# Layernorm, feed-forward, attention, feed-forward on 8 cores: the f32 stores of x1 and of the output move from POOL's queue to SP's queue

## The chip, the cores and the metric

The kernel runs on the eight NeuronCores of one Trainium2 chip. Each core works on 2 of the 16 sequences by itself; nothing passes between cores. The metric is the device time in microseconds of the slowest core. Engines are named as in the profile: PE is TensorE (matmuls), PEld its weight loads, DVE is VectorE, ACT ScalarE, POOL GpSimd, SP SyncE, which computes nothing here and issues most of the DMAs. q1 is the DMA queue that SP feeds, q0 the one that POOL feeds.

## The reference

```python
# x: (16, 2048, 1024) f32, FFN weights int32 in -127..127, HIDDEN 3072, 16 heads of 64
def ffn(x, w_gate, w_up, w_down):            # weights are scaled by 1/127
    gate = einsum('bsd,hd->bsh', x, wg); up = einsum('bsd,hd->bsh', x, wu)
    return einsum('bsh,dh->bsd', silu(gate) * up, wd)
def attn(x, Wq, bq, Wk, bk, Wv, bv):         # softmax(q k^T / 8) v per head, no output projection
x = x + 0.5 * ffn(layernorm(x))              # x1
x = x + attn(layernorm(x) * ln_g + ln_b)     # x2
x = x + 0.5 * ffn(layernorm(x))              # output, the same FFN weights
```

## The kernel before

**Stages and units.** A core's two sequences (s = 0, 1) pass through units (make_units, L116). An F unit is the feed-forward of 1024 rows (the first two units) or of 512 rows (the other twelve), a Q unit the q, k and v projections of 512 rows. The order is: two F units of 1024 rows (s 0), four Q units (s 0), four F units (s 1), four Q units (s 1), four F units (s 0, second feed-forward), four F units (s 1, second feed-forward). Attention is a second stream of 512 steps per sequence (scores, exp, values), woven in between the ticks of the third and the fifth group of four. The F units that run under it are called shared; they use other PSUM banks. The last four F units stand alone. The prediction calls these four A, B, C and D: they start at about 2517, 2645, 2772 and 2899 us.

**An F unit.** First the gate and up part ("gu"): 24 steps at 512 rows, each 8 matmuls for gate and 8 for up, with weights from a slab. A slab is a pair of 512 KB loads (wgs and wus, slab_load at L673) for two steps at 512 rows; there are 12 in a unit and two slots. Then the down part ("dn"): output pieces of 256 rows by 256 columns of f32 from 48 matmuls each. A unit of 512 rows has 8 pieces, one of 1024 rows 16. The pieces take the down weights in four quarters (wds, 1536 KB, two slots, load_quarter at L695): pieces 0 and 1 use quarter 0, pieces 2 and 3 quarter 1, 4 and 5 quarter 2, 6 and 7 quarter 3 at 512 rows; the prediction's "q3" is the load of quarter 3. DVE evicts each piece (residual, L580): it adds the scaled PSUM to the residual in rb, in place. rb has four slots of 256 KB, so piece R + 4 loads its residual (load_residual, L707) into the slot that piece R's store has left.

**Order of the work.** Every engine runs the same list of ticks (Unit.ticks, L89: 16 for a gu step, 24 for a piece), written out by hand at build time, with each operation at a fixed tick (i, k). An engine's queue is in order: whatever waits on a semaphore holds everything after it on that engine. In ffn_sp (L679) a piece i has at k = 1 load_quarter for every second piece (waits until TensorE is through with the slot) and load_residual of piece i + 2 (waits for the landing of the store of piece i - 2), at k = 5 x_load for the layernorm of the unit after the next one (waits for ln_norm on DVE). C and D have no such x loads, as no unit follows. Attention's loads on SP (load_q, load_xacc) stand between the ticks. In ffn_pool (L801) a piece has at k = 1 the store of piece i - 1 (waits for DVE's residual), at k = 4 in the first unit the store of converted weights, and at k = 5 ln_rstd, two tiny operations of the next unit's layernorm. The last piece is stored at k = 23. POOL also adds the attention output to x1 and stores it as x2 (add_outputs, L1233).

Of the kernel before, what the change touches and what calls it, by code (L numbers as in the profile page):

```python
# [115 lines left out]
def make_units():  # L116
# [6 lines left out]
    units += [Unit("F", 1, g, 512 * g, ffn=1) for g in range(4)]  # L123
    t = j = J = Q = R = 0
    for u in units:
# [10 lines left out]
N_R = UNITS[-1].R0 + UNITS[-1].nd  # L136
# [30 lines left out]
def build_program():  # L167
# [67 lines left out]
    rb = at("rb", 20480, 4 * 512, F32)  # L235
# [56 lines left out]
    s_do = sem("s_do")  # L292
    d_r = sems("d_r", 4)
    d_ro = sems("d_ro", 4)
# [43 lines left out]
    def target(u):  # L338
        return x1s[u.s].ap() if u.ffn == 0 else out_d.ap()[u.s]
# [100 lines left out]
    def int_slot(c):  # L440


        return 2 if c < 6 else (c - 6) % 3
# [235 lines left out]
    def ffn_sp(e, u, pv, nx):  # L679
        G = u.G  # L680
        src = x_d.ap()[u.s] if u.ffn == 0 else x2s[u.s].ap()

        def next_slab(c):

            J = u.J0 + c
            if (u.from_int and c < 12) or (c == 12 and (nx is None or nx.kind == "Q")):
                return
            if c >= 2:
                e.wait_ge(s_u, u.j0 + 2 * u.nth * (c - 1))
            if J == 12:  # L690
                for q in range(4):
                    e.wait_ge(d_wb[q], 16 * 6)
            slab_load(e, J)

        def load_quarter(c):  # L695
            Q = u.Q0 + c
            if (u.from_int and c < 4) or (c == 4 and (nx is None or nx.kind == "Q")):
                return
            if c >= 2:
                e.wait_ge(s_dn, u.R0 + u.tp * (c - 1))  # L700
            if Q == 4:
                e.wait_ge(d_wb[4], 16 * 6)
                e.wait_ge(d_wb[5], 16 * 6)
            e.dma_start(wds[:, (Q % 2) * 6144:(Q % 2 + 1) * 6144],
                        wdT.ap()[Q % 4]).then_inc(d_wd[Q % 2], 16)

        def load_residual(d):  # L707
            R = u.R0 + d
            sl = R % 4
            oq, tp = d // u.tp, d % u.tp  # L710
            if R >= 4:
                e.wait_ge(d_ro[sl], 16 * (R // 4))
            r0 = u.row + tp * 256
            if u.ffn == 1 and d == 0:
                await_x2(e, u.s, u.row)
            e.dma_start(rb[:, sl * 512:(sl + 1) * 512].rearrange("p (a t) -> p a t", a=2),
                        src[r0:r0 + 256, oq * 256:(oq + 1) * 256].rearrange(
                            "(a p) t -> p a t", p=128)).then_inc(d_r[sl], 16)

        def load_int_gu(J):  # L720
            if J >= 12:
                return
            for w, srcw in ((0, wg_d), (1, wu_d)):
                after(e, s_cv[w], J)
                e.dma_start(wint[:, w * 2048:(w + 1) * 2048], srcw.ap()[J]).then_inc(d_wi[w], 16)

        def load_int_dn(c):
            if c >= 12:
                return
            w = int_slot(c)  # L730
            if c in (6, 7):
                e.wait_ge(s_cv[w], 12)
            else:
                after(e, s_cv[2], c if c < 6 else c - 2)
            e.dma_start(wint[:, w * 2048:(w + 1) * 2048],
                        wd_d.ap()[c // 3][:, (c % 3) * 2048:(c % 3 + 1) * 2048]
                        ).then_inc(d_wi[w], 16)

        for what, i, k in u.ticks():
            if what == "pro":  # L740
                if i == 0 and k == 0:
                    for l in range(4):
                        x_load(e, u.t0 + l)
                    load_int_gu(0)
                    e.dma_start(gch[:], g_d.ap()).then_inc(d_cst, 16)
                    e.dma_start(bch[:], b_d.ap()).then_inc(d_cst, 16)
                    e.dma_start(bqk[:, 0:8], bq_d.ap()).then_inc(d_cst, 16)
                    e.dma_start(bqk[:, 8:16], bk_d.ap()).then_inc(d_cst, 16)
                if k == 3 and 1 <= i <= 4:
                    x_load(e, u.t0 + i + 3)  # L750
                if i == 5 and k == 4:
                    load_int_gu(1)
                    load_int_dn(0)
            elif what == "gu":
                c = i // (2 * u.nth)
                if i % (2 * u.nth) == 0 and k == 1:
                    next_slab(c + 1)
                if i == 2 and k == 0 and pv is not None and pv.kind == "Q":
                    e.wait_ge(s_v, 32 * (pv.s + 1))
                    load_quarter(0)  # L760
                if i == u.nu - 6 and k == 0:
                    load_residual(0)
                    load_residual(1)
                if u.G == 1024 and k == 8 and 8 <= i < 12:
                    x_load(e, u.t0 + i)
                if u.from_int and k == 4 and (i == 2 or (i % 4 == 0 and i > 0)):
                    load_int_gu(c + 2)
                    if c % 2 == 1 and c < 11:
                        load_int_dn(c // 2 + 1)
                    if c == 10:  # L770
                        load_int_dn(6)
                        load_int_dn(7)
                    if c == 11:
                        load_int_dn(8)
                if u.s == 0 and u.ffn == 0 and u.g == 2 and k == 8 and i >= 36:
                    if i == 36:
                        e.wait_ge(d_w, 16 * 12)
                    m = i - 36
                    e.dma_start(w16.ap()[m], w3[:, m * 2048:(m + 1) * 2048]).then_inc(d_w16, 16)
                if u.chain and i == 1 and k == 8:  # L780
                    attention_sp_begin(e, 1 - u.s)
            elif what == "dn":
                if k == 1:
                    if i % u.tp == 0:
                        load_quarter(i // u.tp + 1)
                    if i + 2 < u.nd:
                        load_residual(i + 2)
                if u.from_int and k == 3:
                    if u.tp <= i < u.tp + 3:
                        load_int_dn(9 + i - u.tp)  # L790
                if nx is not None and nx.kind == "Q" and i == 0 and k == 2:
                    if nx.s == 0:
                        e.wait_ge(d_w16, 16 * 12)
                    e.wait_ge(s_u, u.j0 + u.nu)
                    for c in range(4):
                        projection_load(e, nx, c)
                if nx is not None and k == 5 and 1 <= i <= 4:
                    x_load(e, nx.t0 + i + 3)
            yield

    def ffn_pool(e, u, pv, nx):  # L801
        dst = target(u)

        def store(d):
            R = u.R0 + d
            sl = R % 4
            oq, tp = d // u.tp, d % u.tp
            r0 = u.row + tp * 256
            e.wait_ge(s_do, R + 1)
            e.dma_start(dst[r0:r0 + 256, oq * 256:(oq + 1) * 256].rearrange(  # L810
                "(a p) t -> p a t", p=128),
                rb[:, sl * 512:(sl + 1) * 512].rearrange("p (a t) -> p a t", a=2)
            ).then_inc(d_ro[sl], 16)

        def store_gu(J):
            for w, (buf, d) in enumerate(((wgs, wgT), (wus, wuT))):
                e.wait_ge(s_cv[w], J + 1)
# [10 lines left out]
        for what, i, k in u.ticks():  # L828
# [5 lines left out]
            elif what == "gu":  # L834
# [8 lines left out]
                if u.s == 0 and u.ffn == 0 and u.g == 2 and k == 5 and i % 2 == 0 and i < 24:  # L843
                    c = i // 2
# [7 lines left out]
                if u.chain:  # L852
                    bound_pool(e, 1 - u.s, i, k)
            elif what == "dn":
                if k == 1 and i >= 1:
                    store(i - 1)
                if u.from_int and k == 4:
                    if u.tp <= i < u.tp + 3:
                        store_dn(6 + i - u.tp)
                    if 2 * u.tp <= i < 2 * u.tp + 3:  # L860
                        store_dn(9 + i - 2 * u.tp)
                if nx is not None and k == 5 and i < nx.nl:
                    ln_rstd(e, nx.t0 + i)
                if k == 23 and i == u.nd - 1:
                    store(i)
            yield


# [390 lines left out]
    with nc.Block("all") as blk:  # L1259
        @blk.sync  # L1260
        def _(e):
            st, done = stream(e, ffn_sp, qkv_sp), 0
            for s in range(2):
                advance(st, START[s] - done)
                for i in range(512):
                    attention_sp(e, s, i)
                    advance(st, ticks_of(i))
                done = START[s] + STEP_TICKS
            for _ in st:
                pass  # L1270

        @blk.tensor
        def _(e):
# [48 lines left out]
        def _(e):  # L1322
# [32 lines left out]
                done = START[s] + STEP_TICKS  # L1355
            for _ in st:
                pass
            for c in range(4):
                e.wait_ge(d_ro[c], 16 * (N_R // 4))

    es.close()
    return nc
# [37 lines left out]
```

## Time and profile before

| | us |
|---|---|
| runs | 3411.21 and 3036.41; median of the two 3223.81 |
| profiled execution | 3033.57, span 3031.7, clock of the cores 0.997 to 0.999 |
| spans of the 8 cores | 3024.9 to 3031.7 |
| PE busy | 2981.5 (98%) |
| DVE busy | 1143.0 (38%) |
| ACT busy | 1392.6 (46%) |
| POOL busy | 315.7 (10%) |
| DMA packets on q1 (SP) | 445.72 MB, 45.8% of 16 engines' time |
| DMA packets on q0 (POOL) | 75.51 MB, 7.2% |
| store x1s<-rb, out<-rb, 64 of 256 KB each | median from issue to landing 4.9 and 5.8 |
| load wds<-wdT, 52 of 1536 KB | 9.4 |

The span is that of the slowest core, from its first to its last instruction. Busy time is the time in which an engine has an instruction under way; issuing a DMA is not counted. The time from issue to landing runs from the start of the issuing instruction to the semaphore's last increment. The two runs lie 12% apart; the profiled execution is beside the faster one.

### The profile page before, as it was taken

Reading aid. Unit: us, or ns where it says so; the run is one execution under the profiler, and the core shown is the slowest. Engines: PE = TensorE matmul, PEld = TensorE weight load, DVE = VectorE, ACT = ScalarE, POOL = GpSimd, SP = SyncE. Lnnn points to the kernel's source line nnn. Section 1 sums busy time; section 2 is a strip of 40 time slices with the busy share of each in tenths; the row PEclk is TensorE's granted clock in tenths of the full one; section 3 lists DMA queues with packets and bytes.
Section 4 is the critical chain, followed back from the end, with each engine's and each line's share of the span. In section 5 each row is a group of like instructions: output and inputs, shape, how many; then the busy total and the mean of one; then the engine's idle time right before and its main releaser. Section 6 shows DMA issues by size and latency. Waiting matters only on the chain.

```text
span 3031.7 us, 67247 instructions; the slowest of 8 cores (3024.9 to 3031.7 us)
## 1 busy us (share of the span) xinstructions
PE 2981.5 (98%) x25354; PEld 1675.8 (55%) x25354; DVE 1143.0 (38%) x2112; ACT 1392.6 (46%) x1539; POOL 315.7 (10%) x560
## 2 busy tenths in 40 slices
PE   6999999999999999999999999999999999999998
PEld 3458448544465464564654446546456465647656
DVE  5343123565433424434456543342442431223311
ACT  1110110123777767777732377776777772010110
POOL 1112001100011010110110001101011010101000
PEclk9999999999999999999999999999999999999999
DMA  8876746556355344363565634534446345646554
GB/s 270 290 248 220 174 155 208 182 165 191 101 162 174 123 156 159 131 201 110 175 198 168 192 101 161 174 123 156 159 131 202 111 161 176 231 165 223 174 176 159
DMA packets 164310, 525.52 MB, mean 173 GB/s; under 512 B 17824, under 2 KB 66976, under 8 KB 152736
## 3 DMA queue, kind: packets, MB, share of 16 engines
q1 hardware_dynamic: 142240, 445.72, 45.8%
q0 software_dynamic: 21760, 75.51, 7.2%
q8 instruction: 214, 3.51, 0.5%
q14 instruction: 96, 0.79, 0.1%
HBM read 443.56 MB, written 83.89 MB: 174 GB/s over the span
## 4 chain that ended last, share of the span: by engine, by line
PE 90%; DMA 4%; DVE 2%; issue 2%; ACT 1%; SPq 0%; POOL 0%; DVEq 0%; ACTq 0%; POOLq 0%
PE psF L488 20%; PE psS L488 19%; PE psF L532 11%; PE psV L532 10%; PE psV L1194 9%; PE psS L1177 9%; PE psS L920 7%; PE psS L935 2%; PE psV L935 2%; DMA wint<-L_ffn_w_up 2%; PE psF L402 1%; ACT eb L1215 1%; DMA wus<-wuT 1%; DVE hsb L578 0%; DVE thb L570 0%
## 5 line engine op out<-in xcount | busy, mean ns | idle before, releaser
L1215 ACT ACTIVATE eb<-psS,cb 128x1024 bf16<-128x1024 f32 x1024 | 1084.4, 1111 | 363.7 <-PE psS L1177 363.7
L1194 PEld LDWEIGHTS psV<-Vs,eb 128*128 128x128 bf16 x8192 | 341.4, 97 | 268.2 <-issue 187.7
L550 ACT ACTIVATE thb<-psS 128x512 f32<-128x512 f32 x192 | 114.6, 597 | 779.2 <-PE psS L488 774.3
L488 PE MATMUL psF<-xnf,wus 128*128 128x512 bf16 x1536 | 411.4, 379 | 4.6 <-DVE hsb L578 4.3
L488 PE MATMUL psF<-xnf,wgs 128*128 128x512 bf16 x1536 | 411.0, 379 | 1.1 <-DVE gsb L627 0.7
L1194 PE MATMUL psV<-Vs,eb 128*128 128x65 bf16 x8192 | 409.8, 193 | 0.0
L532 PE MATMUL psF<-wds,hsb 128*128 128x256 bf16 x3072 | 396.8, 273 | 0.0
L488 PE MATMUL psS<-xnf,wgs 128*128 128x512 bf16 x1536 | 367.4, 382 | 6.2 <-DVE wus L597 3.3
L488 PE MATMUL psS<-xnf,wus 128*128 128x512 bf16 x1536 | 365.1, 381 | 2.4 <-DVE hsb L578 2.4
L532 PE MATMUL psV<-wds,hsb 128*128 128x256 bf16 x3072 | 340.4, 273 | 1.3 <-DMA wds<-wdT 1.3
L532 PEld LDWEIGHTS psV<-wds,hsb 128*128 128x128 bf16 x3072 | 299.5, 98 | 37.0 <-issue 1.6
L578 DVE TENSOR_TENSOR hsb<-psS,thb 128x512 bf16<-128x512 f32 x192 | 132.5, 691 | 487.0 <-PE psS L488 484.0
L1177 PE MATMUL psS<-qst,kst 64*128 64x512 bf16 x2048 | 311.5, 381 | 4.2 <-ACT eb L1215 4.2
L532 PEld LDWEIGHTS psF<-wds,hsb 128*128 128x128 bf16 x3072 | 275.5, 98 | 35.5 <-issue 8.5
L570 DVE SCALAR_TENSOR_TENSOR thb<-thb,gsb 128x512 f32<-128x512 f32 x192 | 135.1, 704 | 358.7 <-ACT thb L553 358.7
L488 PEld LDWEIGHTS psS<-xnf,wgs 128*128 128x128 bf16 x1536 | 150.8, 98 | 189.7 <-issue 13.1
L488 PEld LDWEIGHTS psS<-xnf,wus 128*128 128x128 bf16 x1536 | 150.7, 98 | 185.5 <-issue 6.5
L627 DVE COPY gsb<-psF 128x512 f32<-128x512 f32 x192 | 132.6, 691 | 179.1 <-PE psF L488 179.0
L488 PEld LDWEIGHTS psF<-xnf,wus 128*128 128x128 bf16 x1536 | 128.9, 98 | 122.8 <-issue 25.2
L488 PEld LDWEIGHTS psF<-xnf,wgs 128*128 128x128 bf16 x1536 | 129.7, 98 | 111.8 <-issue 13.2
L1244 POOL TENSOR_TENSOR xacc<-xacc,ytm 128x256 f32<-128x256 f32 x128 | 90.0, 721 | 971.3 <-DVE ytm L1230 888.4
L974 ACT ACTIVATE stg<-psS,bqk 128x512 bf16<-128x512 f32 x64 | 43.9, 687 | 263.6 <-PE psS L920 257.6
(89 smaller groups left out, 1917.9 us busy)
## 6 DMA issues: line engine op xcount, KB each, us to landing
wgs<-wgT SPq DMA_DIRECT2D x156, 512.0 KB, 3.8
wus<-wuT SPq DMA_DIRECT2D x156, 512.0 KB, 4.9
wds<-wdT SPq DMA_DIRECT2D x52, 1536.0 KB, 9.4
xb<-L_attn_x SPq DMA_DIRECT2D x32, 512.0 KB, 6.5
rb<-L_attn_x SPq DMA_DIRECT2D x64, 256.0 KB, 5.6
x1s<-rb POOLq DMA_DIRECT2D x64, 256.0 KB, 4.9
xb<-x1s SPq DMA_DIRECT2D x32, 512.0 KB, 7.1
wgs<-w SPq DMA_DIRECT2D x32, 512.0 KB, 5.6
```

The source lines that it names most:

```text
L488: inst = e.matmul(out, w[:, o:o + 128], x[:, dc * G + th * 512: dc * G + (th + 1) * 512], start=(dc == 0), stop=(dc == 7))
L532: inst = e.matmul(out, h[:, o:o + 128], wds[:, (Q % 2) * 6144 + hc * 256: (Q % 2) * 6144 + (hc + 1) * 256], start=(hc == 0), stop=(hc == 23))
L550: e.activation(th, gate_bank(u, j), AF.Silu, scale=QS).then_inc(s_gc, 1)
L570: e.scalar_tensor_tensor(out=t, in0=t, scalar=1.0, in1=gsb[:, sl * 512:(sl + 1) * 512], op0=ALU.add, op1=ALU.mult).then_inc(s_t, 1)
L578: e.tensor_mul(out, up_bank(u, j), t).then_inc(s_h, 1)
L627: e.tensor_copy(gsb[:, (j % 2) * 512:(j % 2 + 1) * 512], gate_bank(u, j)).then_inc(s_gc, 1)
L920: inst = e.matmul(qk_bank(n), w_slot(P)[:, o:o + 128], x[:, k * 512:(k + 1) * 512], start=(k == 0), stop=(k == 7))
L935: inst = e.matmul(v_bank(n), x[:, k * 512 + ti * 128: k * 512 + (ti + 1) * 128], wds[:, ov * 4096 + k * 512: ov * 4096 + (k + 1) * 512], s ...
L1177: inst = e.matmul(bank(psS, 2 * (i % 2) + par), kst[64 * par:64 * par + 64, hp * 2048 + r * 128: hp * 2048 + (r + 1) * 128], qst[64 * par: ...
L1194: inst = e.matmul(bank(psV, par)[:, qt * 65:(qt + 1) * 65], eb[:, (i % NE) * 1024 + par * 512 + qt * 128: (i % NE) * 1024 + par * 512 + (q ...
L1215: e.activation(eb[:, (i % NE) * 1024:(i % NE + 1) * 1024], psS[:, (i % 2) * 1024:(i % 2 + 1) * 1024], AF.Exp, bias=cb8[:, hp:hp + 1], scal ...
L1244: e.tensor_tensor(x, x, y.rearrange("p (q c) -> p q c", q=4), op=ALU.add).then_inc(s_xa, 1)
```

## The change

Only the place of the stores differs. They are issued by SP at k = 6 of the next piece (after the quarter, residual and x loads of that piece), the unit's last one at k = 23, and the final wait for all stores moves along.

```diff
@@ ffn_sp
+        def store(d):
+            R = u.R0 + d
+            sl = R % 4
+            oq, tp = d // u.tp, d % u.tp
+            r0 = u.row + tp * 256
+            e.wait_ge(s_do, R + 1)
+            e.dma_start(target(u)[r0:r0 + 256, oq * 256:(oq + 1) * 256].rearrange(
+                "(a p) t -> p a t", p=128),
+                rb[:, sl * 512:(sl + 1) * 512].rearrange("p (a t) -> p a t", a=2)
+            ).then_inc(d_ro[sl], 16)
@@ ffn_sp, "dn"
+                if k == 6 and i >= 1:
+                    store(i - 1)
+                if k == 23 and i == u.nd - 1:
+                    store(i)
@@ ffn_pool: the same store() goes
@@ ffn_pool, "dn"
-                if k == 1 and i >= 1:
-                    store(i - 1)
...
-                if k == 23 and i == u.nd - 1:
-                    store(i)
@@ end of SP's program (before: end of POOL's)
+            for c in range(4):
+                e.wait_ge(d_ro[c], 16 * (N_R // 4))
```

## Rows read from the trace of the kernel before

**Rows 1.** The page: busy us, share, instructions; PE's busy tenths in 40 slices.

```profile
PE 2981.5 (98%) x25354; PEld 1675.8 (55%) x25354; DVE 1143.0 (38%) x2112; ACT 1392.6 (46%) x1539; POOL 315.7 (10%) x560
...
PE   6999999999999999999999999999999999999998
```

**Rows 2.** The chain that ended last, in A: start us, us, what.

```profile
2612.97 9.60 DMA out<-rb
2624.06 10.84 DMA wds<-wdT
```

**Rows 3.** Waits of PE and SP: engine line waited for: us, times, longest.

```profile
PE psV L532 <- DMA wds<-wdT: 1.3, 1, 1.3
PE psS L488 <- DMA wus<-wuT: 0.4, 1, 0.4
...
SPq L712 <- DMA out<-rb: 126.5, 20, 9.1
```

**Rows 4.** Timeline of PE in A: start, us, what, [idle before, releaser].

```profile
2635.15 10.64 PE L532 MATMUL psV<-wds,hsb 128*128 128x256 bf16 x96 [1.31 <-DMA wds<-wdT]
```

**Rows 5.** Timeline of SP's queue in A, pieces 1 and 2: start, us, issue.

```profile
2607.73 0.33 SPq L361 DMA_DIRECT2D xb<-x2s  x1
...
2612.70 0.37 SPq L716 DMA_DIRECT2D rb<-x2s  x1
2613.45 1.69 SPq L361 DMA_DIRECT2D xb<-x2s  x1
```

**Rows 6.** Timeline of POOL in A: the store of piece 0.

```profile
2607.28 0.79 POOL L810 DMA_DIRECT2D out<-rb  x1 [3.19 <-DVE rb L586]
```

**Rows 7.** B: quarter 3's issue, its landing, the chain to the end, last store.

```profile
2751.05 0.32 SPq L704 DMA_DIRECT2D wds<-wdT  x1
...
DMA to landing us min/median/max: 9.3/9.3/9.3
...
2754.03 18.34 PE psV L532 x168
...
2773.80 0.72 POOL L810 DMA_DIRECT2D out<-rb  x1 [4.52 <-DVE rb L586]
```

**Rows 8.** D: issue and landing of quarter 2 and of store 1.

```profile
2992.99 0.33 SPq L704 DMA_DIRECT2D wds<-wdT  x1
...
DMA to landing us min/median/max: 7.8/7.8/7.8
...
2994.34 0.72 POOL L810 DMA_DIRECT2D out<-rb  x1 [4.51 <-DVE rb L586]
...
DMA to landing us min/median/max: 6.8/6.8/6.8
```

**Rows 9.** D: slab issues; landings of the wgs and wus issued at 2905.94, 2906.30.

```profile
2905.94 0.32 SPq L676 DMA_DIRECT2D wgs<-wgT  x1
...
2912.85 0.32 SPq L676 DMA_DIRECT2D wgs<-wgT  x1
...
DMA to landing us min/median/max: 3.8/3.8/3.8
...
DMA to landing us min/median/max: 4.7/4.7/4.7
```

**Rows 10.** Timeline at the end of the kernel: the last eviction and store.

```profile
3024.53 0.69 DVE L586 SCALAR_TENSOR_TENSOR rb<-psV,rb 128x512 f32<-128x512 f32 x1 [4.55 <-PE psV L532]
...
3025.78 0.72 POOL L810 DMA_DIRECT2D out<-rb  x1 [4.51 <-DVE rb L586]
```

**Rows 11.** POOL's x2 stores ahead of A; a window: engines' busy, clock, DMA, GB/s.

```profile
2515.34 2.15 POOL L1250 DMA_DIRECT2D x2s<-xacc  x4 [0.56 <-POOL xacc L1244]
...
1533.00:1567.00 34.00, 32.62 (x221) 16.30 (x219) 21.45 (x57) 10.67 (x16) 4.62 (x10) 1.00 1.00 312
```

**Rows 12.** Timeline of POOL in a shared unit: two stores in a row.

```profile
908.11 0.72 POOL L810 DMA_DIRECT2D x1s<-rb  x1 [8.19 <-DVE rb L586]
915.85 0.72 POOL L810 DMA_DIRECT2D x1s<-rb  x1 [7.02 <-DVE rb L586]
```

More of the change, by code:

```diff
@@ L801, in ffn_pool @@
     def ffn_pool(e, u, pv, nx):
[L802 to L813, printed above, removed]
         def store_gu(J):
@@ L1357, in _ @@
                 pass
-            for c in range(4):
-                e.wait_ge(d_ro[c], 16 * (N_R // 4))
     es.close()
```

## The prediction

> **What bounds the kernel now.** I read first the page's busy shares: TensorE's matmuls are busy 98% of the span [rows 1], so a change to the stores can only matter where it leaves TensorE without data. Then the chain of waits, for places where a transfer is a link. In the last 510 us it has an output store that took 9.60 us from issue to landing, followed by a load of a down-weight quarter that took 10.84 us [rows 2]. A link isn't a price, so next the waits: from 2517 us on TensorE stood still for a transfer 1.3 us once for a quarter and 0.4 us once for a slab [rows 3]. SP's queue, on the other hand, waits much for stores already: 20 times for an output store, 126.5 us in all, at the line that loads the residuals [rows 3]. So the stores are hidden today, with one place where the cover is used up: in the first F unit behind the attention (from here A; B, C and D follow it), piece 6 started 1.31 us late because its quarter had only just landed [rows 4]. Of the 50.2 us of the span in which TensorE isn't busy, about half (23 to 30 us) lies in the first of the page's 40 slices, which is 75.8 us long and has the digit 6 [rows 1], long before the first store.
>
> **What moves.** 128 stores of 256 KB leave POOL's queue and go to SP's. Nothing is computed differently and no byte is added. SP's order in an output piece i becomes: quarter load (every second piece at 512 rows), residual load i+2, which waits for the landing of store i-2, x load, then the new wait for DVE's residual i-1 and store i-1. Behind store i-1 stand, in the next piece, a quarter load and residual load i+3, and behind the unit's last store the next unit's slab 1 (c = 1; the two loads of 512 KB).
>
> **POOL.** Its issue took 0.79 or 0.72 us [rows 6, 10]; 128 of them are some 95 us of POOL's queue. POOL is on no link of the chain here, so I count nothing for them. What runs behind them is rsb, the two small operations for the next unit's layernorm; they wait for DVE's statistics anyway. SP gains 128 issues of about 0.37 us, the duration of the residual load with the same pattern [rows 5]: 47 us over the program. SP computes nothing, and its cover is its run-ahead; where that is short is the question below.
>
> **The first edge: the third quarter (q3) of A and B.** In A today: x load at 2607.73, residual 4 at 2612.70, x load from 2613.45 (issue 1.69 us), then residual 5 waits for store 1, which landed at 2612.97 + 9.60 = 2622.57, and q3 goes out at 2624.06 [rows 2, 5]. Afterwards store 0 goes behind the x load: 2607.73 + 0.33 + 0.05 = 2608.1 in place of 2607.28 [rows 5, 6], 0.8 late, so residual 4 is 0.8 late and so is the x load; store 1 then follows at 2613.45 + 0.8 + 1.69 + 0.05 = 2616.0 in place of 2612.97, 3 us late. How much later does it land? Lower bound: not at all, since the same bytes lie ahead of it either way and it landed with them; upper bound: the whole 3 us. I take 1.1, nearer the lower end, as the row in D says that a store beside a quarter lands when the quarter does (below). To that comes store 2's own issue in front of q3, 0.37 + 0.08, and 256 KB ahead of it in the transfers. For these: the second of two slab loads was issued 0.36 later and landed 4.7 us after its issue, the first 3.8 [rows 9], so 512 KB take 1.26 us and 256 KB 0.65. Sum 1.1 + 0.45 + 0.65 = 2.2 us on TensorE in A, where there is no margin (1.3 becomes 3.5). In B q3 goes out at 2751.05 and lands 9.3 later, 2760.35; the 168 matmuls from 2754.03 take 18.34, and q3 is needed when 72 of them are done, 2754.03 + 72/168 x 18.34 = 2761.9 [rows 7]. Margin 1.5; 2.2 - 1.5 = 0.7. C and D load no x (tiles past the end), SP waits there for TensorE before q3 and has stood since store 1 landed; 0 each. Sum 2.9, ends 0 and 8 (the 3 us in place of 1.1 in both units, and a burst of issues that costs 1.4 more, as the 1.69 row shows).
>
> **The second edge: slab 1 of A, B, C and D.** Today SP has issued slab 1 long before the unit starts. Now it stands behind the store of the last piece. B's last piece ended at 2754.03 + 18.34 = 2772.37 and POOL's store began at 2773.80, 1.43 later [rows 7]; at the kernel's end, DVE's eviction was over at 3024.53 + 0.69 = 3025.22 and POOL's store began at 3025.78, 0.56 later [rows 10]. So the eviction is over 0.87 after the last matmul, and SP's store starts at about 0.9, the first half of the slab at 1.35, the second at 1.75, and it lands 4.7 later [rows 9], 6.45, with 0.65 for the store ahead: 7.1. TensorE wants it after one slab's matmuls, the distance of two slab issues: 2912.85 - 2905.94 = 6.91 [rows 9]. That is 0.2 late for C and D. For B I take 0.5, as A's fourth quarter, late by about 2, is still partly ahead of it. For A 1.5: just before it POOL issues four stores of x2 of 512 KB, at 2515.34 [rows 11], 2 MB at 1.26 us per 512 KB, 5 us of traffic of which SP's slab meets about a third. Sum 2.4, ends 0 (a store costs nothing behind data that is fetched anyway) and 9 (all of that traffic, 5, and 1.3 at each of the other three). Between shared units two gu steps, 32 ticks, lie between the store and slab 1's use, with attention in between; a shared piece of 24 ticks takes 7.7 us [rows 12], so the cover is some 10 us against 7.1: nothing.
>
> **The stores' landing.** In D a quarter issued at 2992.99 took 7.8 and landed at 3000.8; the store issued at 2994.34 took 6.8 and landed at 3001.1 [rows 8]. It was on the other queue and still came in behind the quarter. So standing behind it in SP's own queue costs at most the store's own 0.65, in the terms above already. The Trainium skill (DMA: Bandwidth & Descriptors, "Queues, rings and completion order") states the opposite tendency: each DMA engine takes packets in turn from the queues that have work, so a store on a queue of its own shares from its first packet on and doesn't wait for the queue ahead. By that rule the move would cost each store behind a quarter most of that quarter's transfer, which is the way to R1's first form and its 3077; the trace disagrees for this store, which had no such share to lose.
>
> **The rest.** After the last eviction (3025.22) POOL's issue starts 0.56 later [rows 10]; SP's would start 0.05 later and be shorter. Worth 0.5 gained, with the landing unseen for this form: -2 to +1; I take 0 as the block's closing stays. Entries to the projections: DMA is busy 100% of 1533 to 1567 [rows 11], the same bytes in another order: 0, between -2 and +3. Unit 0 and 1 have 1024 rows and four pieces to a quarter: 0.
>
> **Sum.** The profiled execution took 3033.6 us (span 3031.7 and 1.9 around it). 3033.6 + 2.9 + 2.4 = 3038.9, **3039 us**. The median shown, 3223.81, is of two runs of which one took 3411.21; the other, 3036.41, is the one to compare. Under and over 2% of it is what a measurement here tells from no change: 2976 and 3095.
>
> **Rivals.** *R1, the landing becomes SP's clock.* SP now issues store i-1 only after residual i+2, and that only after store i-2 landed: one landing per piece in series. Were each landing the 9.6 us of rows 2, with a piece of 48/168 x 18.34 = 5.24 us [rows 7], SP would fall 4.4 behind for each piece. In A: store 0 at 2608.1 lands at 2617.7, store 1 goes out 2.5 later and lands at 2629.8, q3 1.9 after that at 2631.7 in place of 2624.1, 7.6 late. Twice that (A, B), half of it in C and D without x loads, are 23 us, and slab 1 late by 5 at four entries 20 more: 3077. If the shared units' landings also pass their piece of 7.7 us [rows 12] by a few us, q3 late by 5 in 8 of them gives 40 more, 3117, slower by 2.7%. The point that decides is a mean landing over 5.2 us in A to D and over 7.7 in the shared units. For: 9.6 here. Against: 6.8 in D, and the pieces' stores without a quarter beside them; only every second store has one. Chance 0.12 for the first form, 0.04 for the second. *R2, hidden anyway.* Both edges absorb it and the end gains: 3031 to 3035, chance 0.25. For: TensorE waited 1.7 us in all in A to D. Against: A has no margin. *R3, a gain over 2%.* Something that POOL's queue held back frees TensorE: a gain of 2% is 61 us and TensorE is idle for 50.2 [rows 1]; it would have to run faster too: 0.02. *R4, stores earlier under attention.* POOL's stores stand behind its additions of attention results, SP's don't; residuals come earlier, nothing waits for them: inside R2. My forecast, 3036 to 3045: 0.57.
>
> **How the numbers follow.** The range takes in both edges' ends on the slow side (8 + 9 = 17, 3051) and a part of R1; on the fast side the end's -2, the entries' -2 and R2: **3030 to 3054**. Faster 0.02, same 0.93, slower 0.05 (R1's second form and a rest).
>
> **What would show it.** In the trace after: SP's store in A at about 2608 and 2616; q3 at about 2625.6 and TensorE's wait for wds 3.5 us in A, 0.7 in B, none in C and D; slab 1 issued 1.35 us after the unit's last matmul and a wait of 0.2 to 1.5 us for wus at the start of slab 1; the landing of stores beside quarters 6 to 10 us. Wrong would be: TensorE waiting for wds in C or D, or under attention; waits for rb at DVE; a store landing long after the quarter ahead of it; or TensorE's waits unchanged and the time with them.

## The result and the profile after

The changed kernel is slower by a third of a per cent. Its time stands to that of the kernel before as **1.0035 (95% interval 1.0025 to 1.0045)**, 10.6 us of 3034; a second comparison, on another occasion, gave 1.0034 (1.0021 to 1.0047). The medians of all runs were 3047.79 and 3037.37 us; some executions of either kernel had a lower granted clock on one die and took up to 13% longer, the ratios leave these out, and one of them is behind the 3223.81 shown before. The forecast was 3039, 5.4 us over the profiled execution of before; the direction within the 2% band was right, the size half of what came, and the sum's terms were further off than the sum, as their errors partly cancelled.

The page of the changed kernel (columns as in rows 1; then the DMA totals by queue):

```profile
span 3043.8 us, 66961 instructions; the slowest of 8 cores (3032.9 to 3043.8 us)
PE 2968.4 (98%) x25068; PEld 1675.6 (55%) x25354; DVE 1143.4 (38%) x2112; ACT 1391.6 (46%) x1539; POOL 220.5 (7%) x432
DMA packets 188886, 525.52 MB, mean 173 GB/s; under 512 B 17824, under 2 KB 99744, under 8 KB 177312
q1 hardware_dynamic: 177056, 479.28, 48.5%
```

The move is there: POOL's busy time fell from 315.7 [rows 1] to 220.5, and 33.6 MB went over to q1 (445.72 MB before, in the table of the profile before). The bytes in all are the same, 525.52 MB, but there are 188886 packets in place of 164310. That is 24576 more, 192 for each of the 128 stores: on POOL's queue the 1 KB rows of a store travelled four to a packet (64 packets), on SP's they travel singly (256). The count of PE's matmuls is lower because some records are missing; the weight loads are complete.

TensorE's waits show where time was lost (columns as in rows 3):

```profile
PE psS L488 <- DMA wus<-wuT: 12.0, 7, 4.1
PE psV L532 <- DVE rb L586: 2.2, 1, 2.2
```

Over the whole run slabs cost 12.0 us on this core (9.7 of them from A on), and on the eight cores 6.6 to 13.0 us; before they cost 0 to 1.8. The line for wds [rows 3] is missing: on this core no quarter was late enough to be recorded, on the others up to 1.9 us. Instead there is a wait for DVE's rb, in unit 0.

To see what belongs to which stage, I took from each core's trace the start of the first weight load of every stage and formed the differences. The table gives medians over the eight cores, in us. "Changed, again" is the second execution that was profiled, and e1, e3, e6 and e7 are told of below.

| stage | before | changed | changed, again | e1 | e3 | e6 | e7 |
|---|---|---|---|---|---|---|---|
| unit 0, down part | 89.6 | 91.9 | 89.6 | 89.6 | 89.6 | 89.6 | 89.9 |
| first Q unit of sequence 1 | 47.4 | 45.8 | 46.1 | 45.9 | 46.3 | 47.1 | 46.8 |
| A, start to slab 1's first use | 6.80 | 11.07 | 11.07 | 6.80 | 12.68 | 11.68 | 8.28 |
| A, rest of gate and up part | 75.97 | 77.85 | 77.54 | 75.99 | 78.28 | 77.45 | 75.79 |
| A, down part | 44.20 | 44.19 | 44.43 | 44.93 | 43.81 | 44.76 | 44.09 |
| B, start to slab 1's first use | 6.80 | 9.13 | 8.79 | 6.80 | 6.88 | 8.71 | 8.94 |
| B, down part | 43.81 | 43.81 | 43.81 | 43.81 | 43.81 | 43.81 | 43.81 |
| C, start to slab 1's first use | 6.80 | 8.66 | 8.95 | 6.80 | 6.89 | 8.20 | 9.07 |
| D, start to slab 1's first use | 6.80 | 7.68 | 7.88 | 6.80 | 7.05 | 7.08 | 7.60 |
| D, first down matmul to the end | 49.62 | 45.62 | 45.63 | 45.62 | 49.61 | 45.68 | 45.62 |

The slab stages of A to D and A's rest make 11.2 us more in the first execution and 11.1 in the second; the end gives 4.0 back. All shared units, under attention, are the same to 0.1 us in every kernel of this study. Unit 0's down part took 2.3 us more in the first execution; its median hides a spread, 89.6 to 94.9 us over the eight cores (see e5). The first Q unit of sequence 1 is shorter everywhere, in e3 too, where every store is still on POOL, so that isn't the stores' doing.

In A the chain of events reads so. SP's queue of the changed kernel (start, us, issue):

```profile
2508.38 13.86 SPq L726 DMA_DIRECT2D out<-rb  x3
2522.27 1.31 SPq L676 DMA_DIRECT2D wgs<-wgT  x1
2523.62 1.26 SPq L677 DMA_DIRECT2D wus<-wuT  x1
```

and PE's (with the idle time before, and who ended it):

```profile
2520.95 1.67 PE L488 MATMUL psS<-xnf,wgs 128*128 128x512 bf16 x7
...
2531.93 3.46 PE L488 MATMUL psS<-xnf,wgs 128*128 128x512 bf16 x8 [4.12 <-DMA wus<-wuT]
2535.23 1.89 PE L488 MATMUL psS<-xnf,wus 128*128 128x512 bf16 x8
```

The first half of slab 1 left SP 1.3 us after the unit's start, as worked out. But its issue took 1.31 us, so that the second half left at 2.7 in place of 1.75, and the halves landed 8.2 and 8.1 us after their issues, where 5.35 had been allowed. TensorE stood for 4.12 us. And then its next 8 matmuls took 3.46 us in place of the 1.89 of the line below: the wait was followed by a slower clock. The windows of the changed kernel over the wait, the matmuls after it, and what follows (span, busy of PE, PEld, DVE, ACT, POOL, then granted clock, DMA share, GB/s) show it:

```profile
2527.00:2532.00 5.00, 0.88 (x5) 0.29 (x4) 0.69 (x1) 0.00 (x0) 0.00 (x0) 0.97 1.01 350
2532.00:2535.40 3.40, 3.40 (x9) 1.16 (x10) 0.00 (x0) 0.00 (x0) 0.00 (x0) 0.54 0.24 99
2535.40:2540.00 4.60, 4.55 (x22) 2.08 (x22) 0.69 (x1) 1.19 (x2) 0.00 (x0) 1.00 0.02 5
```

The granted clock is 0.54 in the middle stretch, near the level of 1.2 GHz, and 1.00 after it. The DMA engines are at 1.01 with 350 GB/s in the first stretch: slab 1 didn't wait for an empty slot, it came in with everything else that was under way, on engines that were busy throughout.

At the other end of the kernel the trace of after has the last store, to be set beside rows 10, and, at the line where the program's block closes, each engine's closing DRAIN, an instruction that the prediction hadn't looked at:

```profile
3041.36 0.37 SPq L726 DMA_DIRECT2D out<-rb  x1
...
L1257 POOLq DRAIN  x1: 7217/7217/7217, 2891.4 to 2891.4; - x1
L1257 SPq DRAIN  x1: 7/7/7, 3043.6 to 3043.6; - x1
```

and the drain of the kernel before (duration in ns three times, then the start in us):

```profile
L1259 POOLq DRAIN  x1: 3090/3090/3090, 3028.4 to 3028.4; - x1
```

Before, POOL waited for its store to land and then drained for 3.09 us with the whole core waiting. Now POOL has drained some 145 us before the end, and SP's drain takes 7 ns.

### The profile page after: what moved, and what is told of

Read it like the earlier page. It is cut to its first block, busy times and chain, and to the rows that moved or that the text cites. A ratio compares the mean times of both kernels' runs of the same rounds, so it can differ in the third digit from the quotient of the medians.

```text
span 3043.8 us, 66961 instructions; the slowest of 8 cores (3032.9 to 3043.8 us)
## 1 busy us (share of the span) xinstructions
PE 2968.4 (98%) x25068; PEld 1675.6 (55%) x25354; DVE 1143.4 (38%) x2112; ACT 1391.6 (46%) x1539; POOL 220.5 (7%) x432
## 2 busy tenths in 40 slices
DMA packets 188886, 525.52 MB, mean 173 GB/s; under 512 B 17824, under 2 KB 99744, under 8 KB 177312
## 4 chain that ended last, share of the span: by engine, by line
PE 87%; DMA 6%; DVE 2%; issue 2%; ACT 2%; SPq 0%; DVEq 0%; POOL 0%; ACTq 0%; POOLq 0%
PE psF L488 19%; PE psS L488 18%; PE psF L532 11%; PE psV L532 9%; PE psV L1192 9%; PE psS L1175 8%; PE psS L918 7%; DMA wus<-wuT 2%; PE psS L933 2%; PE psV L933 2%; DMA wint<-L_ffn_w_up 2%; DMA x1s<-rb 2%; PE psF L402 1%; ACT eb L1213 1%; DVE hsb L578 1%
## 5 line engine op out<-in xcount | busy, mean ns | idle before, releaser
L488 PE MATMUL psF<-xnf,wus 128*128 128x512 bf16 x1466 | 394.9, 379 | 9.7 <-DVE hsb L578 5.8
L488 PE MATMUL psF<-xnf,wgs 128*128 128x512 bf16 x1430 | 386.2, 379 | 6.4 <-DVE gsb L627 0.7
```

Source lines behind the costliest of these rows:

```text
L488: inst = e.matmul(out, w[:, o:o + 128], x[:, dc * G + th * 512: dc * G + (th + 1) * 512], start=(dc == 0), stop=(dc == 7))
```

## The experiments

### e1: slab 1 ahead of the last stores

```diff
 # next_slab
+            if c == 1 and pv is not None and pv.kind == "F":
+                return
 # "dn"
+                if k == 5 and i == u.nd - 1 and nx is not None and nx.kind == "F":
+                    slab_load(e, nx.J0 + 1)
                 if k == 6 and i >= 1:
                     store(i - 1)
```

> The changed kernel, with one edit: the second slab of the next F unit is issued in the last piece of the unit before it, ahead of the wait and store of piece 6, in place of behind the store of piece 7. Theory P (place in the queue): slab 1 is late because it stands behind the last piece's store. From the unit's start to slab 1's first matmul TensorE then takes 6.8 us in A, B, C and D again (changed kernel: medians over cores 11.1, 9.1, 8.7, 7.7), and the rest of A's gate and up part falls from 77.9 to 76.0; 11 us less, 3036 or so. Unit 0's down part stays at 91.9 and the end stays 4 us shorter than before. Theory Q (the stores' transfers in SP's queue delay every load near them, wherever it stands): A and B stay 2 us or more over 6.8, and something like 5 us come back at most.

Measured: 0.9994 of the kernel before (0.9984 to 1.0004). All four slab stages are 6.80 us again and A's rest 75.99. SP's queue of this kernel at the passage from A to B:

```profile
2636.74 0.42 SPq L706 DMA_DIRECT2D wds<-wdT  x1
2637.24 0.40 SPq L728 DMA_DIRECT2D out<-rb  x1
2637.69 0.73 SPq L676 DMA_DIRECT2D wgs<-wgT  x1
2638.47 0.55 SPq L677 DMA_DIRECT2D wus<-wuT  x1
2639.12 5.45 SPq L728 DMA_DIRECT2D out<-rb  x2
```

The slab goes out with 5 us of the unit to go, the last two stores behind it. Theory P holds: all 128 stores are on SP's queue here, and the whole loss of the slab stages is gone. Unit 0's part had a median of 89.6, against the expectation of 91.9.

### e2: the same, with unit 0's stores on POOL

```diff
+def by_pool(R):
+    return R < 16
...
+        ).then_inc(d_rp[sl] if by_pool(R) else d_ro[sl], 16)
```

POOL's stores count on semaphores of their own here, and each wait for stores waits for both kinds.

> As the run with the slab first, and the 16 stores of unit 0 issued by POOL as in the kernel before (with semaphores of their own). If the 2.3 us that unit 0's down part has lost come from stores and residual loads taking turns in SP's queue (one landing per piece in series), this part takes 89.6 us again, DVE's wait for the residual and TensorE's wait for DVE's rb are gone there, and the whole is 2 us under the run with the slab first, some 3033 to 3035: faster than the kernel before by 3 to 5 us, as the end is 4.0 us shorter and the second projection entry 1.6 us. If unit 0's loss comes from the bytes alone, it stays at 91.9.

Measured: 0.9997 (0.9987 to 1.0007), no better than e1, with unit 0's part at 89.61. There was next to nothing left to win in time: in e1 one core of eight had lost anything in this part (0.9 us). The waits, though, answer the question. Over unit 0's down part DVE waited for the residual's landing on all eight cores in e1, 5 to 33 us, and on none in e2. So these waits do come from stores in SP's order, as the first explanation has it; whether they reach TensorE differs from one execution to the next (e5).

### e3: the wait alone; e4: all the waits

Both are the kernel before with waits added in SP's program and all stores on POOL. e3 has the lines for the last piece, e4 the first two also:

```diff
+                if k == 6 and i >= 1:
+                    e.wait_ge(s_do, u.R0 + i)
+                if k == 23 and i == u.nd - 1:
+                    e.wait_ge(s_do, u.R0 + u.nd)
```

> The kernel before, all stores on POOL; SP only waits at the last piece of every F unit for DVE's last residual, at the place where the changed kernel stores. Theory P: slab 1 is issued about 0.9 to 1.3 us after the last matmul and A to D lose nearly what they lose in the changed kernel: A 4, B 2, C and D 1 to 2, the stores on the other queue taking off at most some tenths each; with A's rest 9 to 11 us over before, and no gain at the end (POOL's drain stays), so 3045 to 3048, no faster than the changed kernel. Theory Q: the wait alone costs 0 to 2 us in all, 3037 to 3039.

> The kernel before, all stores on POOL; SP waits at every place where the changed kernel stores, 128 waits. Against the run with 12 waits this adds only waits within a unit. If standing still for DVE costs SP its run-ahead, unit 0's down part takes 91 to 92 us and the quarters of A and B come late (down part of A over 45); if unit 0's loss needs the stores themselves in SP's order (each issued late and each landing awaited), it stays at 89.6 to 90 and the time is that of the run with 12 waits within 1 us.

Measured: e3 1.0029 (1.0016 to 1.0042), e4 1.0031 (1.0018 to 1.0045). In time e3 is near the changed kernel, but by stages only A fits theory P: 12.68 us, more than the 11.07 of the changed kernel, and 2.3 in A's rest. B, C and D lose 0.08, 0.09 and 0.25. So the wait alone costs next to nothing where nothing else is under way, and the expectation of this run (B 2, C and D 1 to 2) is wrong. Why A loses more here than with the stores on SP stays open: the slab was issued 1.4 us earlier (medians over the cores) and yet landed 1.6 us later. The waits within the units (e4) cost nothing more: A 12.40 and 77.51, B 6.97, C 7.06, D 6.90, unit 0 at 89.60.

On the slowest core of e3, slab 1 of A left at 2516.7, the second half landing 11.3 us after its own issue. Then TensorE's clock, in windows before the wait's end and after it:

```profile
2524.10:2527.60 3.50, 0.00 (x0) 0.00 (x0) 0.00 (x0) 0.00 (x0) 0.00 (x0) 0.84 1.01 313
2527.60:2531.00 3.40, 2.37 (x6) 0.87 (x7) 0.00 (x0) 0.00 (x0) 0.00 (x0) 0.50 0.57 234
```

### e5: the changed kernel once more

> The changed kernel as it is, beside the kernel before on this chip, as the runs with the slab first showed no loss in unit 0's down part (89.6 us) though their stores there are those of the changed kernel (91.9 in its profile). If that loss belongs to the changed kernel, it is here again, over 91; if it came from that execution's slower memory, the part takes 89.6 to 90.5 here. The slab stages in A, B, C and D should be long on any chip: 10 to 12, 8.5 to 9.5, 8 to 9, 7 to 8, and the total 8 to 11 us over the kernel before.

Measured: 1.0034 (1.0021 to 1.0047). The slab stages are long again (11.07, 8.79, 8.95, 7.88), and the median of unit 0's part is 89.60. But the loss there isn't an accident of the first execution. In every kernel whose unit 0 stores are SP's, DVE waits there for the residual's landing. On the slowest core of the first execution, over unit 0's down part (columns as in rows 3):

```profile
DVE rb L586 <- DMA rb<-L_attn_x: 36.7, 8, 6.3
```

Over the same window the kernel before shows none on any core, and neither do e2, e3, e4, e9, e10 and e12, with these stores on POOL. It is the taking of turns that R1 describes (store, landing, residual load, next store). TensorE is covered against most of it, but not always: with these stores on POOL no core of any profiled execution took over 89.7 us for the part; with them on SP six of the seven profiled executions have cores that did, the changed kernel's first on six cores up to 94.9, its second on one with 90.4, e7 on four up to 94.8, e8 on four up to 94.2. What makes it large in one execution and small in another stays open.

### e6: the last store on POOL, SP still waits

```diff
+    return any(R == u.R0 + u.nd - 1 for u, n in zip(UNITS, UNITS[1:])
+               if u.kind == "F" and n.kind == "F")
...
                 if k == 23 and i == u.nd - 1:
+                    if by_pool(u.R0 + i):
+                        e.wait_ge(s_do, u.R0 + u.nd)
```

> The changed kernel, but the last store of each F unit that another F unit follows goes to POOL's queue, while SP still waits for DVE at its place; so slab 1 is issued at the same moment as in the changed kernel, 0.4 us earlier at most, with the stores 0 to 6 on SP. With all stores on POOL and the same wait, B, C and D lost only 0.1 to 0.3 us, against 2.3, 1.9 and 0.9 in the changed kernel. Theory S: what makes the difference is the last store itself, directly ahead of the slab; then B, C and D fall to about 7.0 here. Theory T: it is the backlog of the fourth quarter and stores 5 and 6, late in SP's queue; then B and C stay at 8.3 or more and D falls by 0.6 or less.

A single execution, with a span of 3041.6 us. B 8.71, C 8.20, D 7.08, against 9.13 and 8.79, 8.66 and 8.95, 7.68 and 7.88 in the two executions of the changed kernel. Between the theories, then: B behaves as T has it, C nearly (T had 8.3 or more), and D falls by more than T allowed, to what e3 had there. The 0.1 to 0.8 us in question are SP's time for the last store's issue more than the store's transfer: the slab's second half leaves 0.54 us earlier here, and at D it lands 5.3 us after its issue with the last store on either queue. What stays in B and C, 1.9 and 1.4, is the backlog: the second half lands 6.9 and 6.4 us after its issue, against 5.1 in e3, which differs in the stores 0 to 6 being POOL's. The trace shows one way to it: with their x loads, A and B send their last quarter late. In A of the changed kernel (slowest core):

```profile
2646.97 0.42 SPq L704 DMA_DIRECT2D wds<-wdT  x1
2647.48 8.07 SPq L726 DMA_DIRECT2D out<-rb  x3
2655.60 0.46 SPq L676 DMA_DIRECT2D wgs<-wgT  x1
2656.11 0.44 SPq L677 DMA_DIRECT2D wus<-wuT  x1
```

That is a quarter of 1536 KB that took 10.4 us to land, three stores and then the slab, whose second half landed 7.2 us after its issue; the unit began at 2654.2. At the passage from B to C the quarter left at 2778.81, 7.4 us ahead of C's start; from C to D, without x loads, at 2904.39, 10.4 ahead of D's, as before (2761.97 and 2772.37 on core 7 at B to C, 10.4). How much of the 1.9 and 1.4 is the quarter's and how much the stores' wasn't separated.

### e7: the x2 stores ahead of A made small

```diff
+        if hp == 5 and s == 1 and qg == 3:
...                                     # full stores, awaited, some 100 us earlier
+            w = 64 if s == 1 and qg == 3 else 1024
-                e.dma_start(x2s[s].ap()[r0:r0 + 128, :], xacc[:, c * 1024:(c + 1) * 1024]
+                e.dma_start(x2s[s].ap()[r0:r0 + 128, 0:w], xacc[:, c * 1024:c * 1024 + w]
```

> The changed kernel; the four x2 stores that POOL issues just ahead of A store 64 of 1024 columns (so x2 of these rows stays at an older value from a full store made some 100 us earlier). If A's larger loss, 4.3 us in slab 1's stage and 1.9 after it, comes from those 2 MB, the stage falls from 11.1 to B's and C's level, 8 to 9, and the rest of the gate and up part from 77.9 to 76.0 to 76.5; if it comes from the order in SP's queue alone, it stays over 10.5. B, C and D unchanged.

A single execution: A 8.28 and its rest 75.79, in place of 11.07 and 77.5 to 77.9; B, C and D as in the changed kernel. The largest wait for a slab at A's entry is 1.91 us, on the slowest core, and the matmuls after it run at full pace:

```profile
2533.49 1.89 PE L489 MATMUL psS<-xnf,wgs 128*128 128x512 bf16 x8 [1.91 <-DMA wus<-wuT]
```

So 2 MB on POOL's queue cost A 2.8 us of waiting and, with the slower clock and slab 2 behind a late slab 1, 1.8 to 2.1 more. The Trainium skill (Trainium Kernel Development and Optimization, "Key Constraints") says that DMAs of SP's, ScalarE's and POOL's queues run on the same 16 engines and interleave; the trace agrees, with the slab of one queue held up by the stores of the other.

Whether the slower clock follows isn't told by the pause's length alone. Here are two more waits for slab 1 in the changed kernel, one of 2.12 us with slow matmuls behind it (second execution, core 7, C) and one of 3.62 without (first execution, core 3, A):

```profile
2790.68 3.27 PE L488 MATMUL psS<-xnf,wgs 128*128 128x512 bf16 x8 [2.12 <-DMA wus<-wuT]
...
2524.96 1.89 PE L488 MATMUL psS<-xnf,wgs 128*128 128x512 bf16 x8 [3.62 <-DMA wus<-wuT]
```

### e8: the final wait on POOL; e10: on SP, with the stores on POOL

e8 is the changed kernel with the four final waits moved from the end of SP's program to the end of POOL's. e10 is the kernel before with them moved the other way:

```diff
 # e10, end of SP's program
+            for c in range(4):
+                e.wait_ge(d_ro[c], 16 * (N_R // 4))
 # end of POOL's
-            for c in range(4):
-                e.wait_ge(d_ro[c], 16 * (N_R // 4))
```

> The changed kernel, with the last wait for all stores on POOL as in the kernel before, and all stores still on SP. The time from the last eviction to the end was 6.5 us before and is 2.4 now; 3.09 of it was POOL's closing drain, which began when its wait ended. If the drain's length comes from POOL's own recent DMA, it is near 0 here and the end stays within 0.5 of 2.4; if it is what any drain of POOL takes after a wait, the end is 3 us longer again, 5.5.

> The kernel before with one edit: the final wait for all stores is SP's in place of POOL's; all 128 stores stay on POOL. POOL's closing drain then begins right after its last store's issue and runs beside the store's flight of 2.6 us, in place of after it. If the drain takes a fixed 3.1 us, the end comes 2.3 to 2.6 us earlier, 47.0 to 47.3 in place of 49.6; if it takes 6.6 as in the run with the final wait on POOL and no store there, it comes 0 to 1 us later. Everything else unchanged.

Measured: in e8, a single execution, D's last stage is 52.23 us, 6.6 over the changed kernel. POOL, whose last DMA was some 520 us back, drained for even longer than before:

```profile
L1257 POOLq DRAIN  x1: 6594/6594/6594, 3042.4 to 3042.4; - x1
```

Neither of the two expectations (nothing, or 3 us) holds; but the step is plain: what stands on the path is POOL's drain after POOL's last wait. In e10 the last stage was 48.02 (cores 4 to 7, 49.62 before), 1.6 shorter: the drain of 4.15 us begins with the last store's issue and outlasts its flight. The total comparison, 0.999 (0.9957 to 1.0024), is too wide to show it. In the traces of e10 and e11 cores 0 to 3 have a granted clock of 0.988 to 0.989 (cores 0 and 1 in e9, 2 and 3 in e12), and took some 26 us longer in unit 0's gate and up part; hence the cores named.

### e9 and e12: only D's stores on SP; e11: e1 again

e9 has by_pool(R) as R < N_R - 8: 120 stores stay on POOL, D's 8 and the final wait are SP's. e12 is e9 again.

> Only the 8 stores of the last unit, D, are issued by SP, the other 120 by POOL as in the kernel before; the final wait is SP's. No unit follows D and it loads no x, so by the theory of the slab's place none of the loss remains: every stage from unit 0 to D's gate and up part as in the kernel before (slab 1's stage 6.8 in all four), D's down part unchanged, and the time from D's first down matmul to the end 45.6 in place of 49.6 us. That is 4 us under the kernel before, a ratio of 0.9987. If instead the shorter end is an effect of POOL having issued no store for the whole kernel, the end stays near 49.6.

> The kernel with slab 1 ahead of the last stores once more, on another chip, beside the one with only D's stores on SP. Both have the 4 us at the end; this one has besides the third quarter of A late (+0 to 1 us in A's down part, as in its first profile). Expected 0.9990 against the kernel before, 0.5 to 1 us behind the other.

> The kernel with only D's 8 stores on SP once more on another occasion, as its first comparison left an interval of 0.994 to 1.000. By the shorter end alone, 3.9 to 4.0 us of 3034, the ratio is 0.9987, with an interval of about 0.001 to either side; all stages before D's down part as in the kernel before.

Measured: e9 0.997 (0.9941 to 0.9999), e11 0.9993 (0.9983 to 1.0003), e12 1.0011 (0.9973 to 1.0048). By stages e9 and e12 do what was expected: 6.80 in all four slab stages and 45.69 in D's last, 3.9 us less. The ratios alone don't establish it, as they lie on both sides of 1, with intervals several times the 0.0013 in question. What widens them is that runs with and without a core at 0.99 of the clock are mixed, in other shares for each kernel. Among those with one, the medians are 3053.32 us (e9, 6 runs) against 3057.59 of the kernel before (16), and 3053.66 (e12, 7) against 3057.58 (8), 4.3 and 3.9 us less, and no run of e9 or e12 among them is as long as the shortest of the kernel before beside it. So the gain shows in the times too, though in a grouping that was made after the runs. e11 repeats e1's ratio; in that execution A's down part took 46.6 us on cores 4 to 7 (44.2 before), so with slab 1 in its place the late third quarter is what remains. It was 44.9 in e1.

## Why the prediction was wrong, by its own steps

**What bounds the kernel, and where to look: right but for unit 0.** The loss that came every time lies where SP's run-ahead was used up, in the last four units; nothing moved under attention. Unit 0's down part is the place that was overlooked (below).

**The second edge (slab 1 of A to D): the term that failed, 2.4 us worked out, about 11 measured.** The first part of it held: SP's store starts 0.9 us after the last matmul and the slab's first half leaves at about 1.35. Four things were mis-sized or missing. The figures are medians over the cores:
- *When TensorE wants the slab.* The prediction took 6.91 us after the last matmul, the distance of two slab issues. But TensorE loads a unit's first weights before the last matmul of the unit before it has ended, some 0.3 us before (matmuls and weight loads of the kernel before, B to C, core 7):

```profile
2771.34 1.04 PE L532 MATMUL psV<-wds,hsb 128*128 128x256 bf16 x8
2772.10 1.50 PEld L488 LDWEIGHTS psS<-xnf,wgs 128*128 128x128 bf16 x8
```

  Slab 1's first weights are loaded 6.80 us after the unit's first, and where they wait for the landing, 0.21 us after it. So the landing is wanted 6.3 us after the last matmul, 0.6 earlier than assumed, in each of the four. With the 0.2 of the forecast this is nearly all of D's 0.9; the slab took 5.3 and 5.5 us to land there, about the 5.35 allowed.
- *The slab's landing.* 5.35 us came from a quiet stretch, where slabs follow one another and nothing else runs [rows 9]. It was 7.8 in A, 6.8 and 6.4 in B, 6.3 and 6.6 in C. In A these are the x2 stores: the prediction let SP's slab meet a third of their 5 us, 1.5, and e7 gives 2.8 for the wait, part of which is the next point. In B and C they are the quarter and the stores that SP had sent late, 1.9 and 1.4 (e6); the prediction had 0.3 more for B, "as A's fourth quarter, late by about 2, is still partly ahead of it", and overlooked that C stands behind B, which also has x loads.
- *The issues in A.* The first half's took 1.3 us in place of 0.4, so the second left 0.9 later than in B to D; in e7, with small x2 stores, it didn't.
- *The clock.* The wait of 4.12 us was followed by a stretch near half clock, 1.6 us for 8 matmuls. The prediction let a stall cost its own length only. It is part of A's 1.9 behind the wait; the rest of that, slab 2 being late in turn, wasn't separated.

The upper end of that term, 9, was also too low.

**The first edge (q3 of A and B): too large, 2.9 worked out, 0 measured in A and B in the changed kernel's two executions (-0.01 and +0.2; 0).** The lateness itself was right: in A the third quarter left 0.7 to 2.9 us after the start of piece 4 on the eight cores, where it had left 0.4 to 1.4 before. But it landed 8.9 to 10.6 us after its issue, no slower than the 8.3 to 10.8 of before, so the 0.65 for another 256 KB ahead of it didn't come on top. And the margin was read on core 7, the one with the largest such wait of all eight, 1.3 us [rows 4]; four had none. Where the slab's repair takes away the other loss, e1 and e11 show 0.7 and 2.4 us of this edge (e11 on cores 4 to 7).

**The end: taken as 0, measured -4.0.** "I take 0 as the block's closing stays" is the step that failed. POOL's closing drain of 3.09 us was in the trace of before, between the landing at 3028.4 and the span's end, and I hadn't asked what filled those 3.3 us. The rest, 0.9, is the shorter way from the eviction to the landing.

**Unit 0: put at 0 for having "1024 rows and four pieces to a quarter", measured 2.3 and 0.0 in the medians of the two executions, up to 5.3 us on a core.** A quarter's cover was looked at there, and not the landings that SP's own queue waits for; see e5. The entries to the projections cost nothing, as worked out.

**R1** was right in kind in unit 0, where store landings became SP's clock (DVE's 36.7 us of waits, one of the signs that the prediction named for being wrong), and in A and B's last quarters; in A to D it wasn't what TensorE waited for. Its sign that stores would land far behind the quarter ahead of them didn't come; in A they took 4.2 to 10.5 us on the slowest core.

The stages that the change moved every time add up to 7.2 and 7.1 us of medians in the two executions (11.2 and 11.1, less 4.0); the timed comparisons say 10 to 11. Part of the difference is the medians: in the mean over the cores A to D are 8.3 and 8.5 us longer, and unit 0's down part adds 2.2 and 0.1. Another part is that the time is the slowest core's: over the runs behind the second ratio the slowest core is 9.8 us longer than before, the mean of the eight 8.9. What is left is within the interval of that ratio, some 4 us to either side. (In the prediction's bounds 2976 and 3095 two bases are mixed, 3036.41 for the one and 3034 for the other; nothing hangs on it.)

## What to carry to other kernels

When an operation that waits is put into an in-order queue, look less at the operation and more at what stands behind it, and put that ahead: moving one pair of loads past two stores took away the whole loss of 128 moved stores. Price a load that has lost its head start with the landing of loads in the traffic of that moment, not of a quiet stretch, and see at what time, to a few tenths of a microsecond, its data are wanted: 0.6 us taken wrong there came four times. Add a price for a slower clock behind a pause if the traces show such stretches. Read the last microseconds of a trace, too, for the queue whose closing drain everyone waits for.

## What was new about the hardware

- A pause of TensorE of about 4 us (a granted clock of 0.97 still over the pause) was followed by 3.4 us at 0.54 of the clock, and the 8 matmuls took 3.46 instead of 1.89 us. The 1.91 us of e7 and a wait of 3.62 weren't followed by it, one of 2.12 was (3.27 us for the 8 matmuls).
- POOL's closing drain took 3.09 us before, 4.15 in e10, 6.59 in e8, 7.22 in the changed kernel and 9.2 to 10.2 in e6. The time since POOL's last DMA doesn't explain it: in e6 the drain began with the issue of its last store, in e8 some 520 us after it, in the changed kernel some 370. Why its length differs stays open. SP's took 7 to 131 ns.
- A store with rows of 1 KB made 64 packets on POOL's queue and 256 on SP's. No cost of it was seen: behind a last store on SP's queue and with that store on POOL's (e6), the slab of D landed 5.3 us after its issue.
